# Another queue order in the feed-forward part of an attention and feed-forward layer on eight cores

## The chip, the cores and the metric

The kernel runs on all 8 cores of one Trainium2 chip. Each core works on its own 2048 rows (two sequences of 1024 tokens) and exchanges nothing with the others. The time is that of the slowest core, in microseconds (us) of the device. A core has five engines that run their own queues in order and meet only through semaphores: TensorE (PE; its weight loads stand apart as PEld), VectorE (DVE), ScalarE (ACT), GpSimd (POOL) and SyncE (SP), which issues all DMAs here.

## What is computed

The reference, cut to what matters, in float32, for x of 16 x 1024 x 512:

```
q, k, v = split(x @ Wqkv.T + bqkv)
q, k = rope(rmsnorm(q, gq)), rope(rmsnorm(k, gk))
qf, kf = relu(q), relu(k)                      # 16 heads of 32
vk = einsum('bhlp,bhld->bhpd', [v, 1], kf)     # sums over the sequence
res = einsum('bhpd,bhld->bhlp', vk, qf)
attn = res[..., :-1] / (res[..., -1:] + 1e-6)
y = layernorm(x + rmsnorm(attn @ Wout.T + bout, gout))
prev = y one token earlier (zeros ahead of a sequence)
r = sigmoid((mu_r * y + (1 - mu_r) * prev) @ W_r.T)
u = square(relu((mu_k * y + (1 - mu_k) * prev) @ W_k.T))
out = layernorm(y + r * (u @ W_v.T))
```

## The kernel before

A core's rows are 16 tiles of 128. Every large matrix product is made of three products of rounded parts: the high part of each factor is rounded to a faster format on ACT, and the low part is the rest, subtracted on DVE or POOL (the operations named _high and _low).

The program runs through 33 slots `s`, and each engine has its own list of steps for each slot. The order within an engine is the order in which the lists are written. Nothing is scheduled automatically. Slots 0 to 15 make keys, queries and values, tile by tile. The rest of the attention follows nine slots behind: in slot s it works on tile n = s - 9 (`attn_tile`) and ends tile m = s - 10 (`tail_tile`). From slot 16 on the feed-forward part works on blocks of two tiles: block b has a first slot (s = 16 + 2b) and a second one. So in slots 16 to 25 both parts run side by side, and slots 26 to 31 hold the feed-forward part alone.

The steps that matter, by engine, with their lines in the profile:

- ACT: `q_high` (L697), `o_bias` (L606, puts the bias into the bank of the output product), `o_squares` (L602, squares of the output product, summed), `y_write` (L745, writes y from h_sum), `z_write` (L745, writes the result), `gate_of` (L741, sigmoid), `key_act` (L731 to L736), `before_part` (L713), `mixed_high` (L725).
- DVE: `o_norm` (L985, scales the output product into h_sum and frees its bank), `q_low` (L979, the last read of the transposed queries), `q_denominator` (L954 to L966), `q_scale` (L973), `h_stats` and `z_stats` (both L990 and L992), `y_transpose` (L1002), `mixed` (L1011, blends a token with the one before, one 128-column chunk each), `mixed_low` (L1019), `key_low` (L1024), `gated` (L1031, gate times value product).
- POOL: `o_rms` (L1205, L1208), `residual` (L1214), `inverse_std` and `mean_shift` (L1219, L1222, L1227; small steps, once for y and once for z), `z_residual` (L1244), its own `mixed_low` for the receptance (L1255), `token_before` (L1240).
- TensorE, in a first slot: transposes of the queries, key product, output product, receptance product. In a second slot: transposes, value product, receptance product, output product, value product.

What ties them: o_squares feeds o_rms, o_rms feeds o_norm, o_norm feeds residual, residual feeds h_stats, h_stats feeds the small steps for y, and these feed y_write. gated feeds z_residual, that z_stats, that the small steps for z, and these z_write. y has to be transposed for the next products: `y_transpose` turns 32 x 32 blocks into the buffer `y_blocks`, of which there is one; SP copies it out in four DMAs (`y_mid`, L303) and later back (L318). Ahead of it DVE waits for the four copies of the tile before:

```
                dve.wait_ge(a_yw, t + 1)
                need(dve, y_out, 16 * GROUPS * t)
```

Of the kernel before, what the change touches and what calls it, by code (L numbers as in the profile page):

```python
# [51 lines left out]
def postnorm_layer(nc, x, x_T, w_kqv, b_kqv, g_kq, w_out, b_out, g_out, w_ffn, mu_rk,  # L52
# [12 lines left out]
    BT = 2  # L65
# [44 lines left out]
    with ctx:  # L110
# [474 lines left out]
        def _(act):  # L585
# [230 lines left out]
            for s in range(MIX_START, SLOTS - 1):  # L816
# [26 lines left out]
                elif not second:  # L843
# [7 lines left out]
                    key_act(b, 1)  # L851
                    if m is not None:
                        y_write(m)
                    if n is not None:
                        o_squares(n)
                    z_write(BT * b - 1)
                    gate_of(BT * b)
                else:
# [7 lines left out]
                    if b + 1 < BLOCKS:  # L866
                        mixed_high(b + 1, 0)
                        for i in range(KC, KC + 2):
                            before_part(b + 1, i)
                        mixed_high(b + 1, 1)  # L870
                        for i in range(KC + 2, 2 * KC):
                            before_part(b + 1, i)
                    if m is not None:
                        y_write(m)
                    if n is not None:
                        o_squares(n)
# [5 lines left out]
        def _(dve):  # L882
# [218 lines left out]
            for s in range(MIX_START, SLOTS):  # L1101
# [24 lines left out]
                elif not second:  # L1126
# [4 lines left out]
                    gated(BT * b - 1)  # L1131
                    if s - Y_LAG < TILES:
                        y_transpose(s - Y_LAG)
                    if n is not None and n + 1 < TILES:
                        q_denominator(n + 1)
                    key_low(b, 0)
                    if n is not None and n + 1 < TILES:
                        q_scale(n + 1)
                    if m is not None:
                        h_stats(m)  # L1140
                    z_stats(BT * b - 1)
                    key_low(b, 1)
                else:
                    if m is not None:
                        o_norm(m)
                    if n is not None:
                        q_low(n)
                        if n + 1 < TILES:
                            q_denominator(n + 1)
                            q_scale(n + 1)  # L1150
# [10 lines left out]
                    if m is not None:  # L1161
                        h_stats(m)
# [11 lines left out]
        def _(pool):  # L1174
# [103 lines left out]
            for s in range(MIX_START, SLOTS):  # L1278
# [16 lines left out]
                elif not second:  # L1295
                    mixed_low(b, 0)
                    if m is not None:
                        residual(m)
                    mixed_low(b, 1)
                    z_residual(BT * b - 1)  # L1300
                    if m is not None:
                        inverse_std(0, m, d_mv, p_ve, p_is)
                        mean_shift(0, m, p_is, p_sh)
                    inverse_std(1, BT * b - 1, d_zm, p_zv, p_zi)
                    mean_shift(1, BT * b - 1, p_zi, p_zh)
                else:
                    if m is not None:
                        o_rms(m)
# [66 lines left out]
```

## Time and profile before

| what | us |
|---|---|
| median of three runs | 377.22 (376.41 to 378.45) |
| the profiled execution | 376.0 |
| its span, first to last instruction, slowest core | 374.2 (all cores 372.4 to 374.2) |
| TensorE busy | 347.8 (93%) |
| DVE busy | 269.1 (72%) |
| ACT busy | 227.8 (61%) |
| POOL busy | 191.6 (51%) |

The busy time counts overlapping matrix products in full, so 93% doesn't mean that TensorE is at its peak. In a list of one engine in order of time, each row has its start, its duration, the operation with the names out<-in, and in brackets the time that the engine stood idle before it and whose work ended that. A duration contains the time for which an operation was held after its start. The names are those of buffers: many tiles lie in one buffer `area`, so the line tells the step.

### The profile page before, as it was taken

What the parts mean: (1) busy time and instruction counts of PE and PEld (TensorE: products, weight loads), DVE (VectorE), ACT (ScalarE), POOL (GpSimd) and SP (SyncE); (2) the same over time, 40 slices, a digit from 0 to 9 for tenths busy, and PEclk for the clock granted to TensorE, in tenths of its full rate; (3) what the DMA queues carried; (4) which work ended last, traced back from release to release, by engine and by line L of the source; (5) the groups of instructions that cost most, each with busy time, mean ns of one, the idle gap of its engine ahead of it and who ended that gap; (6) DMA issues with size and microseconds to landing.
All of it is one profiled execution on the core that took longest, in us unless ns stands there. A gap on an engine that the chain in (4) does not pass through costs nothing.

```text
span 374.2 us, 6445 instructions; the slowest of 8 cores (372.4 to 374.2 us)
## 1 busy us (share of the span) xinstructions
PE 347.8 (93%) x2159; PEld 282.0 (75%) x2159; DVE 269.1 (72%) x458; ACT 227.8 (61%) x463; POOL 191.6 (51%) x293
## 2 busy tenths in 40 slices
PE   4998999999999999999699999898998998899993
PEld 3676788887688888888568896785876987797973
DVE  2487666545779788987498987987897849673844
ACT  4576655556666566653779475485565677576651
POOL 1026655442336567655834286385474585616253
PEclk9999999999999999999989999999999999999998
DMA  7986110101101221145360152342332434241011
GB/s 192 309 282 173 30 29 30 31 28 56 58 1 58 59 84 30 44 145 98 118 133 2 28 109 64 77 105 70 71 98 59 84 88 96 74 99 43 30 56 56
DMA packets 54945, 30.83 MB, mean 82 GB/s; under 512 B 35584, under 2 KB 44416, under 8 KB 54912
## 3 DMA queue, kind: packets, MB, share of 16 engines
q1 hardware_dynamic: 54912, 30.42, 29.9%
q8 instruction: 17, 0.28, 0.3%
q14 instruction: 16, 0.13, 0.2%
HBM read 22.02 MB, written 8.39 MB: 81 GB/s over the span
## 4 chain that ended last, share of the span: by engine, by line
PE 41%; DVE 21%; issue 16%; POOL 13%; ACT 8%; DVEq 0%; POOLq 0%; ACTq 0%
DVE area L1011 4%; PE psum_k L389 4%; PE psum_k L392 4%; PE psum_k L391 4%; PE psum_v L389 4%; PE psum_q L389 3%; PE psum_q L392 3%; PE psum_q L391 3%; PE psum_v L391 3%; PE psum_v L392 3%; POOL inv_std L1222 3%; DVE stats L990 3%; DVE q_prod L954 2%; POOL area L1244 2%; PE psum_o L389 2%
## 5 line engine op out<-in xcount | busy, mean ns | idle before, releaser
L1179 POOL TENSOR_TENSOR area<-area 128x256 f32<-128x256 f32 x32 | 23.0, 739 | 55.7 <-DVE area L916 55.7
L1219 POOL TENSOR_SCALAR var_eps<-mean_var 128x1 f32<-128x1 f32 x32 | 9.9, 310 | 69.2 <-DVE mean_var L992 66.8
L389 PE MATMUL psum_q<-wa_hi,key_hi 128*128 128x256 f32 x128 | 37.0, 289 | 1.0 <-DVE wa_lo L1019 1.0
L389 PE MATMUL psum_v<-wa_hi,area_r 128*128 128x512 f32 (+1 forms) x92 | 36.9, 401 | 0.0
L391 PE MATMUL psum_q<-wa_lo,key_hi 128*128 128x256 f32 x128 | 36.2, 283 | 0.0
L392 PE MATMUL psum_q<-wa_hi,key_lo 128*128 128x256 f32 x128 | 36.2, 283 | 0.0
L391 PE MATMUL psum_v<-wa_lo,area_r 128*128 128x512 f32 (+1 forms) x92 | 35.5, 386 | 0.0
L392 PE MATMUL psum_v<-wa_hi,area_r 128*128 128x512 f32 (+1 forms) x92 | 35.4, 385 | 0.0
L1011 DVE SCALAR_TENSOR_TENSOR area<-area,mu 128x256 f32<-128x256 f32 x64 | 30.6, 533 | 4.4 <-ACT area L713 4.4
L745 ACT ACTIVATE y<-h_sum,shift,inv_std 128x512 f32<-128x512 f32 x16 | 13.1, 819 | 31.7 <-POOL shift L1227 31.7
L725 ACT ACTIVATE wa_hi<-area 128x512 fp32r<-128x512 f32 x32 | 19.6, 627 | 19.6 <-DVE area L1011 19.6
L389 PE MATMUL psum_o<-fold_hi,qT_hi 128*128 128x512 f32 x64 | 25.8, 403 | 6.0 <-ACT psum_o L606 6.0
L389 PE MATMUL psum_k<-wa_hi,area_r 128*128 128x512 f32 x64 | 26.5, 414 | 5.1 <-DVE wa_lo L886 3.7
L1244 POOL TENSOR_TENSOR area<-area,y 128x512 f32<-128x512 f32 x15 | 22.8, 1517 | 14.3 <-DVE area L1031 14.3
L1214 POOL TENSOR_TENSOR h_sum<-h_sum,x_res 128x512 f32<-128x512 f32 x16 | 22.0, 1376 | 14.3 <-DVE h_sum L985 14.3
L1179 POOL TENSOR_TENSOR q_ring<-area 128x256 f32<-128x256 f32 x32 | 24.5, 786 | 9.3 <-DVE area L916 9.3
L389 PE MATMUL psum_k<-wa_hi 128*128 128x512 f32 x64 | 25.6, 400 | 3.3 <-POOL wa_lo L1255 3.3
L713 ACT ACTIVATE area<-area,mu_rest 128x256 f32<-128x256 f32 x64 | 27.9, 499 | 0.0
L985 DVE SCALAR_TENSOR_TENSOR h_sum<-psum_o,rms,gain_o 128x512 f32<-128x512 f32 x16 | 12.0, 751 | 20.3 <-POOL rms L1208 20.3
L389 PE MATMUL psum_q<-wa_hi,area_r 128*128 128x512 f32 x64 | 25.8, 403 | 0.7 <-DVE wa_lo L886 0.7
L1024 DVE TENSOR_TENSOR area_r<-area,area_r 128x512 fp32r<-128x512 f32 x16 | 17.2, 1076 | 12.7 <-ACT area L736 12.7
L389 PEld LDWEIGHTS psum_q<-wa_hi,key_hi 128*128 128x128 f32 x128 | 24.5, 191 | 1.7 <-issue 1.6
(171 smaller groups left out, 1082.5 us busy)
## 6 DMA issues: line engine op xcount, KB each, us to landing
area<-x_T SPq DMA_DIRECT2D x16, 256.0 KB, 2.8
x_res<-x SPq DMA_DIRECT2D x16, 256.0 KB, 2.8
y_mid<-y_blocks SPq DMA_DIRECT2D x64, 64.0 KB
area<-y_mid SPq DMA_DIRECT2D x64, 64.0 KB, 2.8
out<-area SPq DMA_DIRECT2D x15, 256.0 KB, 2.1
y<-w_kqv SPq DMA_DIRECT2D x8, 256.0 KB, 7.2
y<-w_ffn SPq DMA_DIRECT2D x6, 256.0 KB, 8.8
q_ring<-w_kqv SPq DMA_DIRECT2D x4, 256.0 KB, 9.6
```

Of the source, the lines that this page charges most:

```text
L389: nc.tensor.matmul(psum, lhs_hi(c), rhs_hi(c), start=(c == 0 and not onto), stop=False, skip_group_check=onto)
L391: nc.tensor.matmul(psum, lhs_hi(c), rhs_lo(c), start=False, stop=False, skip_group_check=onto)
L392: last = nc.tensor.matmul(psum, lhs_lo(c), rhs_hi(c), start=False, stop=(c == KC - 1), skip_group_check=onto)
L713: nc.scalar.activation((mix_k, mix_r)[i // KC][:, c], yT[:, b % 2, c, 0:BLK], ACT.Copy, scale=mu_rest[:, 1 - i // KC, c:c + 1]).then_inc(a ...
L725: nc.scalar.activation(hi[:, c:c + 2], mix[:, c:c + 2], ACT.Copy).then_inc(a_m, 1)
L745: nc.scalar.activation(dst, src, ACT.Identity, bias=shift[:, place, n:n + 1], scale=inv_std[:, place, n:n + 1]).then_inc(done, 1)
L985: nc.vector.scalar_tensor_tensor(out=h_sum[:, n % 2, :], in0=psum_o[:, :], scalar=rms[:, n, SO:SO + 1], in1=gain_o[:, :], op0=ALU.mult, op ...
L1011: nc.vector.scalar_tensor_tensor(out=mix, in0=yT[:, b % 2, c, 1:BLK + 1], scalar=mu[:, 1 - i // KC, c:c + 1], in1=mix, op0=ALU.mult, op1=A ...
L1024: nc.vector.tensor_tensor(uT_lo[:, 2 * i:2 * i + 2], act_u[:, i], f32(uT_hi[:, 2 * i:2 * i + 2]), ALU.subtract).then_inc(d_ul, 1)
L1179: last = nc.gpsimd.tensor_tensor(parts[0][:, :, side], parts[1][:, :, side], parts[2][:, :, 1 - side], ALU.add)
L1214: nc.gpsimd.tensor_tensor(h_sum[:, n % 2, :], h_sum[:, n % 2, :], x_res[:, n % 2, :], ALU.add) \
L1244: nc.gpsimd.tensor_tensor(z[:, t % 2, :], z[:, t % 2, :], y[:, t % Y_RING, :], ALU.add).then_inc(p_z, 1)
```

## The change

No operation is added, removed or altered; steps change places in the lists of ACT, DVE and POOL, from slot 17 on. TensorE's order stays. SP's list stays as well, but its copies out follow y_transpose.

```diff
@@ ScalarE, first slots (and likewise in second slots)
+                    if n is not None:
+                        o_squares(n)
                     if m is not None:
                         y_write(m)
-                    if n is not None:
-                        o_squares(n)
                     z_write(BT * b - 1)
                     gate_of(BT * b)
@@ VectorE, first slots
                     gated(BT * b - 1)
+                    if n is not None and n + 1 < TILES:
+                        q_denominator(n + 1)
+                        q_scale(n + 1)
+                    key_low(b, 0)
+                    if m is not None:
+                        h_stats(m)
+                    key_low(b, 1)
+                    z_stats(BT * b - 1)
                     if s - Y_LAG < TILES:
                         y_transpose(s - Y_LAG)
-                    if n is not None and n + 1 < TILES:
-                        q_denominator(n + 1)
-                    key_low(b, 0)
-                    if n is not None and n + 1 < TILES:
-                        q_scale(n + 1)
-                    if m is not None:
-                        h_stats(m)
-                    z_stats(BT * b - 1)
-                    key_low(b, 1)
@@ VectorE, second slots
                         if n + 1 < TILES:
                             q_denominator(n + 1)
-                            q_scale(n + 1)
+                    if m is not None:
+                        h_stats(m)
+                    if n is not None and n + 1 < TILES:
+                        q_scale(n + 1)
                     if s - Y_LAG < TILES:
                         y_transpose(s - Y_LAG)
...
                         mixed(b + 1, 2)
                         mixed(b + 1, 3)
-                    if m is not None:
-                        h_stats(m)
@@ GpSimd
                     mixed_low(b, 0)
+                    mixed_low(b, 1)
                     if m is not None:
                         residual(m)
-                    mixed_low(b, 1)
                     z_residual(BT * b - 1)
                     if m is not None:
                         inverse_std(0, m, d_mv, p_ve, p_is)
                         mean_shift(0, m, p_is, p_sh)
+                    if tail_tile(s + 1) is not None:
+                        o_rms(tail_tile(s + 1))
                     inverse_std(1, BT * b - 1, d_zm, p_zv, p_zi)
                     mean_shift(1, BT * b - 1, p_zi, p_zh)
                 else:
-                    if m is not None:
+                    if b == 0:
                         o_rms(m)
```

ACT in slots 20 and 21 before, from the end of key_act on: y_write, o_squares, z_write, gate_of, q_high.

```order
L736 ACTIVATE area<-area 128x512
L745 ACTIVATE y<-h_sum,shift,inv_std 128x512
L602 ACTIVATE squares,sum_sq<-psum_o 128x512
L745 ACTIVATE area<-area,shift,inv_std 128x512
L741 ACTIVATE area<-psum_k 128x512
L697 ACTIVATE qT_hi<-psum_t 128x512
```

The same place now:

```order
L736 ACTIVATE area<-area 128x512
L602 ACTIVATE squares,sum_sq<-psum_o 128x512
L745 ACTIVATE y<-h_sum,shift,inv_std 128x512
L745 ACTIVATE area<-area,shift,inv_std 128x512
L741 ACTIVATE area<-psum_k 128x512
L697 ACTIVATE qT_hi<-psum_t 128x512
```

o_squares moved ahead of y_write. POOL in the same two slots before, from the first mixed_low to o_rms; the small steps L1219, L1222 and L1227 stand once for y and once for z:

```order
L1255 TENSOR_TENSOR wa_lo<-area,wa_hi 128x2x256
L1214 TENSOR_TENSOR h_sum<-h_sum,x_res 128x512
L1255 TENSOR_TENSOR wa_lo<-area,wa_hi 128x2x256
L1244 TENSOR_TENSOR area<-area,y 128x512
L1219 TENSOR_SCALAR var_eps<-mean_var 128x1
L1222 TENSOR_TENSOR inv_std<-var_eps,half 128x1
L1227 TENSOR_SCALAR shift<-mean_var,inv_std 128x1
L1219 TENSOR_SCALAR var_eps<-mean_var 128x1
L1222 TENSOR_TENSOR inv_std<-var_eps,half 128x1
L1227 TENSOR_SCALAR shift<-mean_var,inv_std 128x1
L1205 TENSOR_SCALAR mean_sq<-sum_sq 128x1
L1208 TENSOR_TENSOR rms<-mean_sq,half 128x1
```

And now:

```order
L1255 TENSOR_TENSOR wa_lo<-area,wa_hi 128x2x256 x2
L1214 TENSOR_TENSOR h_sum<-h_sum,x_res 128x512
L1244 TENSOR_TENSOR area<-area,y 128x512
L1219 TENSOR_SCALAR var_eps<-mean_var 128x1
L1222 TENSOR_TENSOR inv_std<-var_eps,half 128x1
L1227 TENSOR_SCALAR shift<-mean_var,inv_std 128x1
L1205 TENSOR_SCALAR mean_sq<-sum_sq 128x1
L1208 TENSOR_TENSOR rms<-mean_sq,half 128x1
L1219 TENSOR_SCALAR var_eps<-mean_var 128x1
L1222 TENSOR_TENSOR inv_std<-var_eps,half 128x1
L1227 TENSOR_SCALAR shift<-mean_var,inv_std 128x1
```

residual moved behind the second mixed_low, and o_rms moved between the small steps for y and those for z. DVE in slots 26 and 27 before, from gated on (the attention part is over):

```order
L1031 TENSOR_TENSOR area<-psum_v,area 128x512
L1002 STREAM_TRANSPOSE y_blocks<-y 128x4x4x32
L1024 TENSOR_TENSOR area_r<-area,area_r 128x512
L990 BN_STATS stats<-area 128x6
L992 BN_AGGR mean_var<-stats 128x2
L1024 TENSOR_TENSOR area_r<-area,area_r 128x512
L1002 STREAM_TRANSPOSE y_blocks<-y 128x4x4x32
L1011 SCALAR_TENSOR_TENSOR area<-area,mu 128x256 x4
```

And now:

```order
L1031 TENSOR_TENSOR area<-psum_v,area 128x512
L1024 TENSOR_TENSOR area_r<-area,area_r 128x512 x2
L990 BN_STATS stats<-area 128x6
L992 BN_AGGR mean_var<-stats 128x2
L1002 STREAM_TRANSPOSE y_blocks<-y 128x4x4x32 x2
L1011 SCALAR_TENSOR_TENSOR area<-area,mu 128x256 x4
```

The first slot's y_transpose moved to the end of its slot, where the second slot's follows it, and the two key_low stand together.

## Rows read from the trace of the kernel before

**Rows 1.** Stages: window length, busy us of PE, PEld, DVE, ACT, POOL, clock, DMA.

```profile
230.00:256.00 26.00, 23.90 (x129) 19.53 (x127) 22.09 (x38) 15.82 (x32) 15.70 (x23) 1.00 0.33 82
326.00:344.00 18.00, 17.22 (x99) 15.06 (x98) 11.47 (x19) 11.38 (x22) 8.13 (x12) 1.00 0.32 74
```

**Rows 2.** DVE in order of time, slots 19 to 21; first q_prod's earlier durations.

```profile
L954 DVE SCALAR_TENSOR_TENSOR q_prod<-q_ring,k_sum x8: 646/664/1005, 95.5 to 167.7; 128x512 f32<-128x512 f32 x8
...
232.94 0.69 DVE L979 TENSOR_TENSOR qT_lo<-psum_t,qT_hi 128x512 fp32r<-128x512 f32 x1
233.54 1.25 DVE L954 SCALAR_TENSOR_TENSOR q_prod<-q_ring,k_sum 128x512 f32<-128x512 f32 x1
...
241.43 1.67 DVE L1011 SCALAR_TENSOR_TENSOR area<-area,mu 128x256 f32<-128x256 f32 x4
244.29 0.70 DVE L990 BATCH_NORM_STATS2 stats<-area 128x6 f32<-128x512 f32 x1 [1.19 <-POOL area L1244]
...
245.12 0.75 DVE L985 SCALAR_TENSOR_TENSOR h_sum<-psum_o,rms,gain_o 128x512 f32<-128x512 f32 x1
...
250.38 1.55 DVE L1024 TENSOR_TENSOR area_r<-area,area_r 128x512 fp32r<-128x512 f32 x1
251.86 1.78 DVE L973 SCALAR_TENSOR_TENSOR q_scaled<-q_ring,den 128x512 f32<-128x512 f32 x1
...
258.35 0.75 DVE L985 SCALAR_TENSOR_TENSOR h_sum<-psum_o,rms,gain_o 128x512 f32<-128x512 f32 x1 [2.49 <-POOL rms L1208]
259.16 0.69 DVE L979 TENSOR_TENSOR qT_lo<-psum_t,qT_hi 128x512 fp32r<-128x512 f32 x1
```

**Rows 3.** POOL in order of time, the same slots.

```profile
232.96 1.29 POOL L1214 TENSOR_TENSOR h_sum<-h_sum,x_res 128x512 f32<-128x512 f32 x1 [0.72 <-DVE h_sum L985]
...
247.14 1.30 POOL L1255 TENSOR_TENSOR wa_lo<-area,wa_hi 128x512 fp32r<-128x512 f32 x1 [0.60 <-ACT wa_hi L725]
...
251.35 1.73 POOL L1244 TENSOR_TENSOR area<-area,y 128x512 f32<-128x512 f32 x1
...
255.52 0.46 POOL L1227 TENSOR_SCALAR shift<-mean_var,inv_std 128x1 f32<-128x1 f32 x1
...
257.04 0.27 POOL L1227 TENSOR_SCALAR shift<-mean_var,inv_std 128x1 f32<-128x1 f32 x1
...
257.76 0.55 POOL L1208 TENSOR_TENSOR rms<-mean_sq,half 128x1 f32<-128x1 f32 x1
```

**Rows 4.** ACT in order of time, the same slots.

```profile
251.00 0.61 ACT L736 ACTIVATE area<-area 128x512 f32<-128x512 f32 x1
...
256.74 0.58 ACT L602 ACTIVATE squares<-psum_o 128x512 f32<-128x512 f32 x1
...
257.34 0.82 ACT L745 ACTIVATE area<-area,shift,inv_std 128x512 f32<-128x512 f32 x1
```

**Rows 5.** DVE in order of time, slots 24 and 25.

```profile
297.56 0.75 DVE L985 SCALAR_TENSOR_TENSOR h_sum<-psum_o,rms,gain_o 128x512 f32<-128x512 f32 x1
...
314.63 0.68 DVE L1031 TENSOR_TENSOR area<-psum_kv,area 128x512 f32<-128x512 f32 x1
```

**Rows 6.** DVE in order of time, slot 27.

```profile
326.40 0.71 DVE L1002 STREAM_TRANSPOSE y_blocks<-y 128x512 f32<-128x512 f32 x1 [0.63 <-DMA y_mid<-y_blocks]
328.64 1.69 DVE L1011 SCALAR_TENSOR_TENSOR area<-area,mu 128x256 f32<-128x256 f32 x4 [1.52 <-ACT area L713]
...
331.68 0.69 DVE L1019 TENSOR_TENSOR wa_lo<-area,wa_hi 128x512 fp32r<-128x512 f32 x1 [0.63 <-ACT wa_hi L725]
...
332.89 2.70 DVE L1011 SCALAR_TENSOR_TENSOR area<-area,mu 128x256 f32<-128x256 f32 x4
```

**Rows 7.** POOL in order of time, slots 27 and 28.

```profile
333.06 1.46 POOL L1244 TENSOR_TENSOR area<-area,y 128x512 f32<-128x512 f32 x1 [6.06 <-DVE area L1031]
...
342.96 0.58 POOL L1219 TENSOR_SCALAR var_eps<-mean_var 128x1 f32<-128x1 f32 x1 [1.46 <-DVE mean_var L992]
```

**Rows 8.** SP in order of time, slot 26: the four copies out of tile 14.

```profile
321.35 2.35 SPq L303 DMA_DIRECT2D y_mid<-y_blocks  x4
```

More of the change, by code:

```diff
@@ L872, in _ @@
                             before_part(b + 1, i)
+                    if n is not None:
+                        o_squares(n)
                     if m is not None:
                         y_write(m)
-                    if n is not None:
-                        o_squares(n)
                     gate_of(BT * b + 1)
```

## The prediction

> **What bounds the kernel now.** I read the busy time by stage first [rows 1]. Between 204 and 308 us the last attention tiles and the first feed-forward blocks share the engines, and TensorE is busy 23.90 of 26.00 us, VectorE (DVE) 22.09: nobody is full. After that, in the pure feed-forward stage, TensorE has 17.22 of 18.00 and DVE 11.47. The clock is 1.00 (2.4 GHz) in both, so the clock is no term here. Next I read each engine in order of time over one double slot, which is one first (even) slot and one second (odd) slot [rows 2 to 4].
>
> Write F for the start of o_norm in a first slot and Q for the start of q_low in a second slot. Before, Q is 14.04 us after F (259.16 - 245.12) and the next F 12.18 us after Q (245.12 - 232.94): 26.22 us together [rows 2]. DVE stands still twice in it: 2.49 us ahead of the second slot's o_norm, and 1.19 us ahead of z_stats [rows 2]. The 2.49 end a chain. h_stats ends late on DVE, POOL's shift for y ends at 255.98, y_write follows on ScalarE (ACT), o_squares only then at 256.74 though key_act was done at 251.61, POOL's rms ends at 258.31 and o_norm starts at 258.35 [rows 2 to 4]. The change goes at this chain. A second chain runs beside it and ends at the same time: POOL's second shift (for z) ends at 257.31, z_write starts at 257.34, then gate_of, q_high, and q_low at 259.16 [rows 2 to 4]. So q_low follows z_write by 1.82 us.
>
> **Who shares with whom.** DVE operations with two SBUF inputs and POOL's adds shut each other out. q_prod takes 0.66 us in the attention stage, but 1.25 us when it starts while residual runs (232.96 to 234.25) [rows 2, 3]. A blocked DVE operation ends about 0.56 us after the add (q_scale 253.64, z_residual 253.08); a blocked add ends about 1.15 us after the DVE operation (253.08 against key_low's 251.93) [rows 2, 3]. The four mixed take 1.67 us alone and 2.70 us when z_residual slips in between them [rows 2, 6, 7]: 1.03 us of DVE's time.
>
> The Trainium skill ("SBUF — State Buffer", section "SBUF: two separate sides") calls this shared port pair an exclusive lock, which whoever starts first holds for the whole instruction while the other fully blocks. Taken at its word, an add between two mixed costs DVE all of its 1.29 us and not 1.03, so my sum would be 0.26 us later in each of three double slots, some 0.8 us in all. The row shows 1.03, and I keep it.
>
> **First slots (16 to 24 in steps of two), from F.** The order of the port is what counts, since POOL now has both mixed_low ahead of residual. q_prod has y_transpose's old place, starts at 1.86, and gets the port before the first mixed_low, which is ready at 2.02 (247.14 - 245.12) [rows 2, 3]. q_prod ends at 2.55, mixed_low at 3.72, the second mixed_low (1.26 after) at 4.98. q_scale, blocked, ends at 5.53, residual 1.15 later at 6.68, key_low 0.56 later at 7.24, h_stats with its second step at 8.04, z_residual at 8.39, the second key_low at 8.95. POOL then does the inverse and the shift for y until 10.0; before it was 10.86 (255.98 - 245.12) [rows 2, 3]. o_squares runs on ACT at about 6.5, when key_act is through (251.61 - 245.12) [rows 2, 4]: TensorE has the output product queued right behind the key product that key_act works on. So o_rms follows at once, some 0.87 us (rms alone takes 0.55 [rows 3]), and o_norm may start at 10.9 and not at 13.23. That wait goes. But o_rms now stands ahead of the inverse and the shift for z: they end some 1.25 later (1.33 before, 255.98 to 257.31) at 12.1, before 12.19. z_write, gate_of and q_high follow as ever, and q_low starts at 12.1 + 0.03 + 1.82 = 13.94. **The wait of 2.49 us moves from o_norm to q_low, and the slot gains 0.1 us, not 2.4.**
>
> **Second slots (19, 21, 23), from Q.** residual runs while DVE waits, so q_prod starts free: minus 0.6. h_stats goes ahead of q_scale, so the shift for y and z_residual come early, and the idle 1.19 ahead of z_stats goes. In its place z_residual now falls between the mixed: plus 1.03. mixed_high for the second pair is then 0.2 late and mixed_low waits for it: plus 0.15. Sum: -0.6 - 1.19 + 1.03 + 0.15 = -0.6, so F follows Q by 11.55. Slot 17 has the old residual beside q_prod and gains nothing. Up to the start of o_norm in slot 24 (297.56 before [rows 5]): two slots at the start -0.15, slots 19 and 20, 21 and 22 -0.73 each, slot 23 -0.63, together **-2.24 us**. The unknown here is who gets the port at each turn: one turn is 0.56 to 1.29 us. From both sides: nothing gained or some 0.5 us lost in each slot if POOL's row of adds ends later, up to 2.1 us gained in each double slot (26.00 - 23.90 of TensorE [rows 1]) if q_low doesn't wait.
>
> **y_transpose.** It writes one buffer, y_blocks, and must wait until the four copies of the tile before have landed. The copies start at 321.35 and y_transpose of the next tile starts at 326.40, after a wait of 0.63 for them: 5.05 us [rows 6, 8]. In the full double slots y_transpose ends a first slot at 10.4 after F and stands at Q + 4.0 = 17.9 in the second: 7.5 us, and nothing waits. At the end it is another matter.
>
> Slots 24 and 25, counted from o_norm at 297.56: there is no q_denominator any more. Both mixed_low and residual run from 2.02 to 5.75 on POOL, the first key_low ends at 6.31, z_residual at 7.46, the second key_low at 8.02, z_stats until 8.75, and only then y_transpose, until 9.45. Its copies land at 9.45 + 0.05 + 5.05 = 14.55. In slot 25 o_norm is early (10.0) and h_stats, which waits for residual, is through at 13.5, but y_transpose waits until 14.55 and ends its issue at 15.17. From the first mixed to gated it is 3.64 us in slot 27 (328.64 to 331.68, and 0.60 for one such step as from 232.94 to 233.54) [rows 2, 6]; with the inputs ready I take 3.5. So gated starts at 18.7; before it was 17.07 (314.63) [rows 5]: **+1.63 us**.
>
> Slots 26 and 27: now the transposes of tiles 14 and 15 stand directly behind each other on DVE, with mixed behind the second. Tile 14 follows z_stats and ends at about 326.4 on the clock of before, the copies land at 331.5, and the first mixed starts at 332.1 and not at 328.64 [rows 6]. gated follows 3.5 later at 335.6, before 332.28 (331.68 + 0.60): **+3.32 us**. In this stage nothing takes it up: mixed, gated, z_residual, z_stats, POOL's shift, z_write, gate_of and the next mixed are one closed chain, and TensorE waits for it.
>
> Slots 28 and 29: key_low goes ahead of z_stats, which ends 0.6 later, but POOL's first small step, 0.58 us at 342.96 with key_low beside it, then runs free (a shift that runs free takes 0.27) [rows 3, 7]. By 0.6 less some 0.35 the shift comes 0.24 later: **+0.24 us**. In slot 30 the same is off the end's path.
>
> **Sum.** -2.24 + 1.63 + 3.32 + 0.24 = +2.95. The profiled execution took 376.0 (span 374.2 and 1.8 around it), the three runs have their median at 377.22, 1.2 above. On the profiled one that gives 378.95, on the median **380.2 us**.
>
> **Rivals.**
> The gain comes in full (the other side). If q_low did not wait for z_write, each of the three and a half double slots would gain up to TensorE's 2.1 us, 7.4 in all; with +5.2 from the end that is -2.2: 375.0. It decides where POOL's shift for z ends sooner than about 11 us after F. For it: both waits of DVE are on its path. Against it: POOL's adds and small steps fill its time from 2.0 to 12.1 without a gap. Chance 0.14.
>
> The transposes don't wait: if the copies landed before DVE is there (under 2 us, not 5.05), 3.32 and most of 1.63 would go and the kernel would be at about 375.1. For it only that the copies of 321.35 had a store of 256 KB just ahead; against it that the wait is there before the change, too. Chance 0.06.
>
> POOL's row of adds ends later than I have it, by one more turn of the port in each first slot: nothing gained or 0.5 lost in each double slot, 382.4 to 384. Chance 0.14.
>
> Half: the first part gains twice what I give it, 378. Chance 0.08.
>
> My forecast has the remaining 0.58. A measurement of this kernel tells some 0.5% (1.9 us) from no change, so slower begins at 379.1. Of the 0.58 I put 0.44 above that and 0.14 below. Slower: 0.44 + 0.14 = 0.58. Same: 0.14 + 0.08 = 0.22. Faster: 0.14 + 0.06 = 0.20. The range from 375.0 to 383.0 leaves out the upper half of the third rival and the lower half of the first two.
>
> **What would show it.** In the trace after, DVE's waits ahead of o_norm for POOL's rms must be small, and about as much must stand ahead of q_low, for ACT. POOL's z_residual of a second slot must lie between two mixed, and the wait ahead of z_stats be gone. The double slot must be about 25.5 us. y_transpose must show about 1 us of wait for its copies in slot 25 and about 5 in slot 27. The stage from slot 28 on must keep 17.7 to 17.9 us for two slots. The prediction is wrong if the double slot falls under 24.5, or if the last two transposes don't wait.

## The result, and the profile after

The changed kernel takes 380.36 us (median of five runs, 379.87 to 381.02), the kernel before 377.22 (376.41 to 378.45). The ratio is 1.0081 with a 95% interval of 1.0058 to 1.0105: slower by 0.8%. The profiled execution took 381.02, the span of its slowest core (core 5) is 379.2, and the other cores have 376.1 to 378.0. One thing on the figures further down: where e5, e6, e7, e8 and e9 were timed beside each other, four of the eight cores had a granted clock near 0.88, with the kernel before as well, so their figure is the median span of the other four cores (of each run, then over the runs; one run of e5, with all eight cores there, is left out), to be held against the same figure of the kernel before, 374.5 (374.0 to 375.2 in 22 runs).

Stages of the changed kernel, core 5: window, its length, busy us of PE, PEld, DVE, ACT and POOL, clock, DMA share and GB/s. The second window holds slots 27 and 28, one us later than in [rows 1].

```profile
231.00:257.00 26.00, 24.66 (x132) 20.95 (x131) 22.16 (x40) 16.63 (x33) 16.54 (x25) 0.96 0.35 82
327.00:345.00 18.00, 14.34 (x84) 12.30 (x83) 8.98 (x18) 9.88 (x20) 6.22 (x11) 1.00 0.38 88
```

In the shared stage little is different from [rows 1]. In the other one TensorE has lost: 14.34 us busy of 18.00, before 17.22.

VectorE (DVE) of the changed kernel, slots 19 to 21, in order of time: start, duration, line, operation, names, and in brackets the idle time before it and whose work ended that. These answer to [rows 2].

```profile
231.53 0.75 DVE L985 SCALAR_TENSOR_TENSOR h_sum<-psum_o,rms,gain_o 128x512 f32<-128x512 f32 x1 [0.48 <-POOL rms L1208]
234.68 0.69 DVE L979 TENSOR_TENSOR qT_lo<-psum_t,qT_hi 128x512 fp32r<-128x512 f32 x1 [2.40 <-ACT qT_hi L697]
235.28 0.68 DVE L954 SCALAR_TENSOR_TENSOR q_prod<-q_ring,k_sum 128x512 f32<-128x512 f32 x1
...
239.09 0.84 DVE L1011 SCALAR_TENSOR_TENSOR area<-area,mu 128x256 f32<-128x256 f32 x2
...
240.45 1.91 DVE L1011 SCALAR_TENSOR_TENSOR area<-area,mu 128x256 f32<-128x256 f32 x2
...
245.25 0.69 DVE L990 BATCH_NORM_STATS2 stats<-area 128x6 f32<-128x512 f32 x1
...
246.07 0.73 DVE L985 SCALAR_TENSOR_TENSOR h_sum<-psum_o,rms,gain_o 128x512 f32<-128x512 f32 x1
...
256.87 0.75 DVE L985 SCALAR_TENSOR_TENSOR h_sum<-psum_o,rms,gain_o 128x512 f32<-128x512 f32 x1 [0.48 <-POOL rms L1208]
```

o_norm waits 0.48 where it waited 2.49, and q_low waits 2.40 where it waited for nothing. The 1.19 ahead of z_stats (L990 at 245.25) are gone, and q_prod (L954) takes 0.68 and not 1.25. In return the two mixed at 240.45, with POOL's z_residual between them, take 1.91, against 0.84 for the two ahead of it. The double slot from o_norm to o_norm is 256.87 - 231.53 = 25.34, before 26.22. The granted clock of 0.96 in this stage, before 1.00 (2.4 GHz), is no term in it: in e5 below, which has the same order in these slots, the double slot takes 25.37 at a clock of 1.00 (core 2, second session).

GpSimd (POOL): z_residual between the two mixed, then the first slot that begins at F = 246.07, to be read against [rows 3].

```profile
240.62 1.46 POOL L1244 TENSOR_TENSOR area<-area,y 128x512 f32<-128x512 f32 x1 [0.96 <-DVE area L1031]
...
248.08 2.93 POOL L1255 TENSOR_TENSOR wa_lo<-area,wa_hi 128x512 fp32r<-128x512 f32 x2 [0.59 <-ACT wa_hi L725]
250.97 1.74 POOL L1214 TENSOR_TENSOR h_sum<-h_sum,x_res 128x512 f32<-128x512 f32 x1
252.67 1.73 POOL L1244 TENSOR_TENSOR area<-area,y 128x512 f32<-128x512 f32 x1
...
255.79 0.26 POOL L1227 TENSOR_SCALAR shift<-mean_var,inv_std 128x1 f32<-128x1 f32 x1
...
256.28 0.55 POOL L1208 TENSOR_TENSOR rms<-mean_sq,half 128x1 f32<-128x1 f32 x1
...
257.89 0.26 POOL L1227 TENSOR_SCALAR shift<-mean_var,inv_std 128x1 f32<-128x1 f32 x1
```

ScalarE (ACT) in the same slot, against [rows 4].

```profile
252.47 0.58 ACT L602 ACTIVATE squares<-psum_o 128x512 f32<-128x512 f32 x1
...
256.09 0.82 ACT L745 ACTIVATE y<-h_sum,shift,inv_std 128x512 f32<-128x512 f32 x1 [2.94 <-POOL shift L1227]
258.19 0.82 ACT L745 ACTIVATE area<-area,shift,inv_std 128x512 f32<-128x512 f32 x1 [1.29 <-POOL shift L1227]
...
259.40 0.59 ACT L697 ACTIVATE qT_hi<-psum_t 128x512 fp32r<-128x512 f32 x1
```

o_squares (L602) runs at 252.47, ahead of y_write, and rms is ready at 256.83. But the shift for z ends at 258.15, z_write starts at 258.19, and q_high ends only just ahead of q_low at 260.02.

DVE from slot 24 on, against [rows 5, 6].

```profile
296.76 0.73 DVE L985 SCALAR_TENSOR_TENSOR h_sum<-psum_o,rms,gain_o 128x512 f32<-128x512 f32 x1
...
309.51 0.69 DVE L990 BATCH_NORM_STATS2 stats<-h_sum 128x6 f32<-128x512 f32 x1 [1.95 <-POOL h_sum L1214]
...
311.85 0.71 DVE L1002 STREAM_TRANSPOSE y_blocks<-y 128x512 f32<-128x512 f32 x1 [1.43 <-DMA y_mid<-y_blocks]
...
315.95 0.68 DVE L1031 TENSOR_TENSOR area<-psum_kv,area 128x512 f32<-128x512 f32 x1
...
327.13 0.70 DVE L1002 STREAM_TRANSPOSE y_blocks<-y 128x512 f32<-128x512 f32 x1
332.91 0.71 DVE L1002 STREAM_TRANSPOSE y_blocks<-y 128x512 f32<-128x512 f32 x1 [5.08 <-DMA y_mid<-y_blocks]
...
337.02 0.69 DVE L1031 TENSOR_TENSOR area<-psum_kv,area 128x512 f32<-128x512 f32 x1
...
355.04 0.69 DVE L1031 TENSOR_TENSOR area<-psum_kv,area 128x512 f32<-128x512 f32 x1
```

SyncE (SP), the issues of the copies out of y_blocks, against [rows 8].

```profile
306.36 2.32 SPq L303 DMA_DIRECT2D y_mid<-y_blocks  x4
...
327.86 2.35 SPq L303 DMA_DIRECT2D y_mid<-y_blocks  x4
```

y_transpose (L1002) now waits 1.43 in slot 25 and 5.08 in slot 27, both times for the copies out of its only buffer, which were issued from 306.36 and from 327.86 on.

Where the time went, from o_norm(7) in slot 17, where the change begins, to last_write (L1058). Each number is a difference of two starts on DVE, core 3 before and core 5 after (the slowest of each).

| stretch | before | after | difference | forecast |
|---|---|---|---|---|
| o_norm(7), slot 17, to o_norm(14), slot 24 | 91.65 | 88.84 | -2.81 | -2.24 |
| to gated of slot 25 | 17.07 | 19.19 | +2.12 | +1.63 |
| to gated of slot 27 | 17.66 | 21.07 | +3.41 | +3.32 |
| to gated of slot 29 | 17.69 | 18.02 | +0.33 | +0.24 |
| to last_write | 21.10 | 21.07 | -0.03 | 0 |
| sum | 165.17 | 168.19 | +3.02 | +2.95 |

The medians differ by 380.36 - 377.22 = 3.14. The spans of the two profiled cores differ by 5.0; the 2.0 that the table leaves over lie ahead of o_norm(7) (207.92 against 205.91), where the two programs are alike and where the cores of one execution lie as far apart (204.1 to 205.9 before, 205.2 to 207.9 after).

### The profile page after: what moved, and what is told of

It reads as the page before. It is cut to its first block, busy times and chain, and to the rows that moved or that the text cites. A ratio compares the mean times of both kernels' runs of the same rounds, so it can differ in the third digit from the quotient of the medians.

```text
span 379.2 us, 6445 instructions; the slowest of 8 cores (376.1 to 379.2 us)
## 1 busy us (share of the span) xinstructions
PE 353.3 (93%) x2159; PEld 289.1 (76%) x2159; DVE 269.2 (71%) x458; ACT 228.4 (60%) x463; POOL 188.5 (50%) x293
## 4 chain that ended last, share of the span: by engine, by line
PE 44%; DVE 20%; POOL 10%; issue 9%; ACT 8%; DMA 4%; SPq 3%; DVEq 0%; ACTq 0%; POOLq 0%
DVE area L1011 7%; PE psum_v L389 4%; PE psum_k L389 4%; PE psum_k L391 4%; PE psum_k L392 4%; PE psum_q L389 4%; PE psum_q L392 4%; PE psum_q L391 4%; PE psum_v L391 3%; PE psum_v L392 3%; DVE stats L990 3%; DMA y<-w_kqv 2%; ACT wa_hi L725 2%; PE psum_o L389 2%; PE psum_o L391 2%
## 5 line engine op out<-in xcount | busy, mean ns | idle before, releaser
L1219 POOL TENSOR_SCALAR var_eps<-mean_var 128x1 f32<-128x1 f32 x32 | 9.9, 311 | 57.1 <-DVE mean_var L992 54.6
L389 PE MATMUL psum_v<-wa_hi,area_r 128*128 128x512 f32 (+1 forms) x92 | 37.4, 407 | 0.0
L1011 DVE SCALAR_TENSOR_TENSOR area<-area,mu 128x256 f32<-128x256 f32 x64 | 34.1, 588 | 3.1 <-ACT area L713 3.1
L392 PE MATMUL psum_v<-wa_hi,area_r 128*128 128x512 f32 (+1 forms) x92 | 35.9, 390 | 0.0
L389 PE MATMUL psum_k<-wa_hi,area_r 128*128 128x512 f32 x64 | 27.1, 424 | 3.3 <-DVE wa_lo L886 3.3
L1024 DVE TENSOR_TENSOR area_r<-area,area_r 128x512 fp32r<-128x512 f32 x16 | 18.8, 1172 | 14.3 <-ACT area L736 14.0
L391 PE MATMUL psum_k<-wa_lo,area_r 128*128 128x512 f32 x64 | 26.4, 413 | 0.0
L392 PE MATMUL psum_k<-wa_hi,area_r 128*128 128x512 f32 x64 | 26.2, 409 | 0.0
```

What stands on the lines that cost most here:

```text
L389: nc.tensor.matmul(psum, lhs_hi(c), rhs_hi(c), start=(c == 0 and not onto), stop=False, skip_group_check=onto)
L391: nc.tensor.matmul(psum, lhs_hi(c), rhs_lo(c), start=False, stop=False, skip_group_check=onto)
L392: last = nc.tensor.matmul(psum, lhs_lo(c), rhs_hi(c), start=False, stop=(c == KC - 1), skip_group_check=onto)
L1011: nc.vector.scalar_tensor_tensor(out=mix, in0=yT[:, b % 2, c, 1:BLK + 1], scalar=mu[:, 1 - i // KC, c:c + 1], in1=mix, op0=ALU.mult, op1=A ...
L1024: nc.vector.tensor_tensor(uT_lo[:, 2 * i:2 * i + 2], act_u[:, i], f32(uT_hi[:, 2 * i:2 * i + 2]), ALU.subtract).then_inc(d_ul, 1)
L1219: nc.gpsimd.tensor_scalar(var_eps[:, place, n:n + 1], mean_var[:, place, n, 1:2], LN_EPS, None, ALU.add).then_inc(eps_added, 1)
```

## The experiments

Theory: the loss is the wait of y_transpose for its buffer, at the two places where no attention work fills the time; and the gain of the shared slots stays small because q_low has taken o_norm's place behind z_write. Rivals: the loss comes from other moved steps (h_stats, key_low), and the early steps of the shared slots are worth nothing or more than the traces show.

**e1 and e2: y_transpose back, for one tile or two.** e1 is the changed kernel with the y_transpose of slot 26 behind gated, as it was; e2 has that of slot 24 there as well (`s >= 24`).

```diff
                     gated(BT * b - 1)
+                    if s - Y_LAG < TILES and (s == 26):
+                        y_transpose(s - Y_LAG)
...
-                    if s - Y_LAG < TILES:
+                    if s - Y_LAG < TILES and not (s == 26):
                         y_transpose(s - Y_LAG)
```

> The changed kernel with one step put back: the y_transpose of slot 26 stands again behind gated, as before, and all else stays. My theory: it is the distance of the last two transposes that costs, the one buffer y_blocks being still on its way out. DVE then no longer waits 5 us ahead of the y_transpose of slot 27, the stretch from gated of slot 25 to gated of slot 27 falls from about 21.0 back to about 17.7, and the time goes from 380.4 to about 377.0. Rival: the end of the kernel is longer because key_low now stands ahead of z_stats; then putting the transpose back gains under 1 us, about 379.6 or more.

> The changed kernel with the y_transpose of slots 24 and 26 back behind gated. My theory: the wait for copies in slot 25 (1.4 us ahead of y_transpose) goes too, and gated of slot 25 comes 17.1 after o_norm of slot 24 and not 19.1; so 2.0 us more than with slot 26 alone: about 375.0. Rival: in slot 25 it is h_stats that holds DVE, since it stands right behind o_norm and waits for residual; then putting the transpose back gains under 1 us more, 376.2 or above.

e1 took 376.94, ratio to before 0.9996 (0.9983 to 1.0009); e2 375.87, ratio 0.9961 (0.9949 to 0.9974). One line in one slot is worth 3.4 us (380.36 - 376.94), the whole loss. In e1 the stretch to gated of slot 27 is 331.09 - 313.06 = 18.03 and its y_transpose waits 0.36. The second line brought 1.07, where 2.0 was expected. In the traces (core 0 of each) the stretch to gated of slot 25 goes from 313.06 - 294.01 = 19.05 in e1 to 313.07 - 295.46 = 17.61 in e2, still 0.54 over before. y_transpose no longer waits there, but h_stats, now ahead of the mixed, still stands 1.97 for the residual, as these two rows of DVE in slot 25 of e2 show (core 0).

```profile
305.43 0.75 DVE L985 SCALAR_TENSOR_TENSOR h_sum<-psum_o,rms,gain_o 128x512 f32<-128x512 f32 x1 [1.10 <-POOL rms L1210]
308.15 0.69 DVE L990 BATCH_NORM_STATS2 stats<-h_sum 128x6 f32<-128x512 f32 x1 [1.97 <-POOL h_sum L1216]
```

**e3: the order of the change, with a second buffer.** Tiles 13 and 15 are transposed into q_prod, which the attention no longer uses by then, with a semaphore of their own; no step moves.

```diff
+        def y_place(t):
+            if t in (LAST - 2, LAST):
+                return q_prod[:, :].rearrange("p (j w) -> p j w", j=GROUPS), y_out2, (t - (LAST - 2)) // 2
+            return y_blocks[:, :, :], y_out, min(t, LAST - 2)
...
-                need(dve, y_out, 16 * GROUPS * t)
+                blocks, left, count = y_place(t)
+                need(dve, left, 16 * GROUPS * count)
```

> The changed kernel in its own order, but the transposes of tiles 13 and 15 (slots 25 and 27) write into another buffer, q_prod, whose last use is in slot 23; they have a semaphore of their own. So no transpose of slots 24 to 27 waits for the copies of the one just ahead. My theory: the cost is the wait for the buffer and not the place of the step, so this gives the same as putting both transposes back: about 375.0, and no wait of DVE for DMA in slots 25 and 27. Rival: the place itself costs (the late copies come back late for the next blocks); then the time stays above 378.

It took 375.50, ratio 0.9957 (0.9941 to 0.9974). DVE of e3 in slots 25 and 27, core 0:

```profile
308.86 0.68 DVE L1011 STREAM_TRANSPOSE q_prod<-y 128x512 f32<-128x512 f32 x1
...
324.12 0.69 DVE L1011 STREAM_TRANSPOSE y_blocks<-y 128x512 f32<-128x512 f32 x1
324.73 0.67 DVE L1011 STREAM_TRANSPOSE q_prod<-y 128x512 f32<-128x512 f32 x1
327.30 1.69 DVE L1020 SCALAR_TENSOR_TENSOR area<-area,mu 128x256 f32<-128x256 f32 x4 [1.90 <-ACT area L721]
```

The two transposes stand back to back without a wait, and mixed starts at 327.30, when ACT has its input, and not 6.4 us behind the first transpose. So it was the one buffer and not the place: the late place costs nothing once the buffer is doubled.

**e4: the kernel before, with only the y_transpose of first slots moved behind z_stats and key_low.**

```diff
-                    if s - Y_LAG < TILES:
-                        y_transpose(s - Y_LAG)
                     if n is not None and n + 1 < TILES:
                         q_denominator(n + 1)
...
                     z_stats(BT * b - 1)
                     key_low(b, 1)
+                    if s - Y_LAG < TILES:
+                        y_transpose(s - Y_LAG)
```

> The kernel before with one part of the change alone: y_transpose of the first slots moves to the end of its slot, behind key_low. My theory: it costs some 3.4 us in slot 27 and some 2 us in slot 25, as in the changed kernel, and in slots 18 to 24 h_stats starts 0.6 us sooner, which may give back up to 0.6 in each of four. So 380.2 to 382.6, above the changed kernel or level with it. Rival: the loss of the changed kernel comes from the other moves; then this stays at 377.2 or under.

It took 382.60, ratio 1.0147 (1.0127 to 1.0166), the upper end of what was expected: alone, the move costs the full price, and of the 0.6 us that I had hoped for in each shared double slot next to nothing came (o_norm(7) to o_norm(14) is 91.55, before 91.65). DVE of e4 in slot 20, core 0, shows why:

```profile
250.39 1.82 DVE L1024 TENSOR_TENSOR area_r<-area,area_r 128x512 fp32r<-128x512 f32 x1 [0.91 <-ACT area L736]
...
258.63 0.75 DVE L985 SCALAR_TENSOR_TENSOR h_sum<-psum_o,rms,gain_o 128x512 f32<-128x512 f32 x1 [1.88 <-POOL rms L1208]
```

q_denominator ends sooner, but key_low (L1024) follows it and now stands 0.91 for key_act. In the change q_scale stands there and fills that time. The 0.61 by which o_norm waits less (1.88, not 2.49) are y_transpose's own time, which now lies in that wait.

**e5: the gain of the shared slots alone.** The changed kernel, with y_transpose back in slots 24 and 26 (as e2) and z_stats ahead of the second key_low again where the attention is over.

```diff
...
                     if m is not None:
                         h_stats(m)
-                    key_low(b, 1)
+                        key_low(b, 1)
                     z_stats(BT * b - 1)
+                    if m is None:
+                        key_low(b, 1)
```

> The changed kernel with the y_transpose of slots 24 and 26 back behind gated and, where the attention is over, the old order of key_low and z_stats: what is left of the change is the order within the slots that attention and feed-forward share. My theory: this part gains 2.8 us on its own against the kernel before, so about 374.4, with double slots of 25.3 us. Rival: the shared slots gain because the later part starts from another state, and putting the end back loses it again; then about 377.

> The kernel e5 once more, on another chip, since in its first run one half of the chip was disturbed in every run of every kernel. Theory: the change without the early transposition of tiles 12 and 14 and without the new place of key_low where the attention is over keeps the gain of the shared slots (o_norm(7) to o_norm(14) 88.87 in its first trace, 91.65 before) and loses some 0.5 in slot 25 (17.60 against 17.07): 2.2 below before, 375.0 (374.5 to 375.6). Rival, the shared slots' gain doesn't reach the end: 376.5 to 377.5.

In two sessions of eight runs each the four cores had 372.4 and 372.5, 2.1 below before. On core 2 of the second, o_norm(7) to o_norm(14) is 295.60 - 206.71 = 88.89, gated follows after 17.60, and the next two stretches are 17.66 each: the shared slots give 2.8, slot 25 takes back 0.5, and with z_stats ahead of key_low the 0.33 of each late double slot are gone. In the traces that is also what separates e5 from e2, whose late stretches are 18.03 and 18.01.

**e6: q_high ahead of y_write.** e5, with the q_high that DVE's q_low waits for moved, on ACT, from the head of the second slot to the first slot, behind o_squares. So it is no longer behind z_write.

```diff
                     if n is not None:
                         o_squares(n)
+                        if n + 1 < TILES:
+                            q_high(n + 1)
                     if m is not None:
                         y_write(m)
...
-                    if n is not None:
+                    if n is not None and b == 0:
                         q_high(n)
```

> The same with one more move on ACT: in first slots q_high of the next tile stands right behind o_squares, ahead of y_write, z_write and gate_of. My theory: in the changed kernel DVE waits 2.4 us ahead of q_low only because q_high is queued behind z_write, which waits for POOL's small steps for z. With q_high early q_low follows o_norm at once, from Q - F = 13.95 to about 11.6, and the double slot goes from 25.3 to 23.5 to 24.2, where TensorE becomes the limit: 368.5 to 370.5. Rival: q_low waits in truth for TensorE's transposes, which come late; then q_high moves by under 0.5 us and the time stays within 1 us of the version without this move.

> The kernel e6 once more, on another chip: e5 with ScalarE's q_high of the next tile ahead of y_write, in the first slots. Theory: the wait of 2.40 at q_low was ScalarE's order alone. In e6's first trace a double slot took 23.16 where e5's took 25.35, with TensorE busy 23.18 of 23.18, and o_norm(7) to o_norm(14) 82.66 where e5's took 88.87; after that both are alike. So 6.2 below e5: 368.8 (368.0 to 370.0). Rival, the first trace showed an advantage of the half of the chip that was not disturbed: over 371.

The four cores had 366.5 in the first session and 366.2 in the second (eight runs, 365.3 to 366.7; e5 beside it 371.9 to 373.1): 6.3 below e5 and 8.3 below before. DVE of the second session, core 2:

```profile
229.72 0.75 DVE L987 SCALAR_TENSOR_TENSOR h_sum<-psum_o,rms,gain_o 128x512 f32<-128x512 f32 x1 [0.49 <-POOL rms L1214]
230.39 0.68 DVE L981 TENSOR_TENSOR qT_lo<-psum_t,qT_hi 128x512 fp32r<-128x512 f32 x1
...
242.12 0.73 DVE L987 SCALAR_TENSOR_TENSOR h_sum<-psum_o,rms,gain_o 128x512 f32<-128x512 f32 x1
...
252.95 0.75 DVE L987 SCALAR_TENSOR_TENSOR h_sum<-psum_o,rms,gain_o 128x512 f32<-128x512 f32 x1 [0.49 <-POOL rms L1214]
253.62 0.68 DVE L981 TENSOR_TENSOR qT_lo<-psum_t,qT_hi 128x512 fp32r<-128x512 f32 x1
```

ACT of the same slot, and the stage:

```profile
252.44 0.60 ACT L697 ACTIVATE qT_hi<-psum_t 128x512 fp32r<-128x512 f32 x1 [2.47 <-PE psum_t L470]
252.93 0.81 ACT L745 ACTIVATE y<-h_sum,shift,inv_std 128x512 f32<-128x512 f32 x1
```

```profile
252.95:276.19 23.24, 23.24 (x130) 19.99 (x129) 22.27 (x39) 16.17 (x34) 16.54 (x23) 1.00 0.37 91
```

q_low follows o_norm without a wait; the 2.40 are gone, o_norm's wait for rms stays at 0.49, and the double slot is 252.95 - 229.72 = 23.23. The theory holds: q_low's wait was the order of ACT's queue and not the lateness of TensorE's transposes, though q_high now waits 2.47 for them and ends only 0.6 ahead of q_low.

By its row TensorE is busy for all of the double slot. That its own work is now the limit is not shown. The row of before had 23.90 for about the same products [rows 1], more than the whole double slot now takes, so such a busy time holds more than work. VectorE is busy for 22.27 of the 23.24 as well, and the chain of work that ends with the next o_norm runs over VectorE, GpSimd and ScalarE, without a matrix product.

**e9: the same move of q_high in the kernel before.**

```diff
+                    if n is not None and n + 1 < TILES:
+                        q_high(n + 1)
                     if m is not None:
                         y_write(m)
                     if n is not None:
                         o_squares(n)
...
-                    if n is not None:
+                    if n is not None and b == 0:
                         q_high(n)
```

> The kernel before with the same move of q_high alone (ahead of y_write in the first slots), without any part of the change. Theory: in before it is o_norm that waits (2.49 for o_rms) and q_low follows without a wait, so an earlier q_high has nothing to shorten: 377.2 (376.6 to 377.8), the double slot 26.2 as it was. Rival, the early q_high is worth its 6 us by itself, with or without the change: 371 to 372.

The four cores had 374.6 (374.0 to 374.8, 11 runs), those of the kernel before 374.5. DVE, core 0:

```profile
232.45 0.75 DVE L987 SCALAR_TENSOR_TENSOR h_sum<-psum_o,rms,gain_o 128x512 f32<-128x512 f32 x1 [2.49 <-POOL rms L1210]
...
258.69 0.75 DVE L987 SCALAR_TENSOR_TENSOR h_sum<-psum_o,rms,gain_o 128x512 f32<-128x512 f32 x1 [2.50 <-POOL rms L1210]
```

o_norm waits 2.50 as ever, and the double slot is 258.69 - 232.45 = 26.24. In the first slot, from o_norm to q_low, it is 14.04 before, 13.95 with the change, 259.36 - 245.44 = 13.92 in e9 and 253.62 - 242.12 = 11.50 in e6. Before, two chains ended together: taking away either one gives 0.1, taking away both 2.5. The other 0.8 of the 0.9 that the change gains in a double slot lie in the second slot and don't come from these chains.

**e7: o_rms behind the small steps for z.** e5, with o_rms moved so that the shift for z no longer waits for it.

```diff
-                    if tail_tile(s + 1) is not None:
-                        o_rms(tail_tile(s + 1))
                     inverse_std(1, BT * b - 1, d_zm, p_zv, p_zi)
                     mean_shift(1, BT * b - 1, p_zi, p_zh)
+                    if tail_tile(s + 1) is not None:
+                        o_rms(tail_tile(s + 1))
```

> As the version with the shared order only, but POOL's o_rms in first slots stands behind the small steps for z and not ahead of them. My theory: z_write, gate_of, q_high and q_low come 0.75 us sooner, o_norm 1.3 us later but still ahead of q_low; so 0.75 us less in each of three to four double slots, 371.6 to 372.2. Rival: o_norm is the one that counts (it frees the bank of the output product for TensorE); then later o_norm costs and the time rises above 374.4.

The four cores had 371.5 (371.3 to 372.0), 0.8 below e5 in the same hours, and the double slot is 255.58 - 230.64 = 24.94 on core 0, 0.4 less than e5's and about half of what was expected:

```profile
230.64 0.75 DVE L985 SCALAR_TENSOR_TENSOR h_sum<-psum_o,rms,gain_o 128x512 f32<-128x512 f32 x1 [1.82 <-POOL rms L1212]
231.67 0.69 DVE L979 TENSOR_TENSOR qT_lo<-psum_t,qT_hi 128x512 fp32r<-128x512 f32 x1 [0.28 <-ACT qT_hi L697]
232.28 1.03 DVE L954 SCALAR_TENSOR_TENSOR q_prod<-q_ring,k_sum 128x512 f32<-128x512 f32 x1
...
243.42 0.73 DVE L985 SCALAR_TENSOR_TENSOR h_sum<-psum_o,rms,gain_o 128x512 f32<-128x512 f32 x1
...
255.58 0.75 DVE L985 SCALAR_TENSOR_TENSOR h_sum<-psum_o,rms,gain_o 128x512 f32<-128x512 f32 x1 [1.82 <-POOL rms L1212]
256.61 0.69 DVE L979 TENSOR_TENSOR qT_lo<-psum_t,qT_hi 128x512 fp32r<-128x512 f32 x1 [0.28 <-ACT qT_hi L697]
```

From o_norm to q_low the slot has become 256.61 - 243.42 = 13.19, the 0.75 shorter that were expected (13.95 after the change). But o_norm comes late now, with q_low right behind it, so residual on POOL falls beside q_prod again (1.03, not 0.68), and the way from q_low to the next o_norm is 243.42 - 231.67 = 11.75, where it was 11.39. Half of the gain goes there. Slot 25 takes back some more: from o_norm(7) to o_norm(14) e7 has 87.58 and e5 88.85 (core 0 of each, same session), but to gated of slot 25 18.37 and 17.59, since o_norm of slot 25 comes 1.33 later. The order of the change, o_norm early and q_low late, had this good side.

**e8: e6 with h_stats of slot 25 back behind the last two mixed.**

```diff
-                    if m is not None:
+                    if m is not None and n is not None:
                         h_stats(m)
...
                         mixed(b + 1, 3)
+                    if m is not None and n is None:
+                        h_stats(m)
```

> e6 with h_stats of slot 25 back behind the last two mixed, where it stood before. Theory: the 0.55 that slot 25 lost against before (o_norm(14) to gated 17.62 in e6, 17.07 before) is VectorE standing at h_stats for the residual of GpSimd; with mixed ahead of it that time is filled: 0.5 below e6, 368.3. Rival, slot 25's end is set by o_norm's own wait for o_rms (1.10 in e6) and then nothing changes: equal to e6 within 0.2.

> e8 once more, for the time of the whole chip. Theory: on the four undisturbed cores of the first run the median core took 365.3 where the kernel before took 374.5, that is 9.2 less; with all eight cores undisturbed that gives 377.2 - 9.2 = 368.0 (367.0 to 369.0). Where one half of the chip stays at a granted clock of 0.88, TensorE alone sets that half's time (386 to 388), whatever the order, and the whole time shows nothing of it.

On the four cores it had 365.3 (364.9 to 365.9), 0.85 below e6 in the same hours. Timed once more, over all eight cores, it took **368.65 us (367.68 to 369.55), against 377.48 for the kernel before: ratio 0.9752 (0.9723 to 0.9781)**. That is the fastest version here, with everything of the change but the steps named in e5 and e8, and one more move. DVE of slot 25, core 3:

```profile
301.54 0.75 DVE L987 SCALAR_TENSOR_TENSOR h_sum<-psum_o,rms,gain_o 128x512 f32<-128x512 f32 x1 [1.09 <-POOL rms L1216]
302.21 0.70 DVE L1004 STREAM_TRANSPOSE y_blocks<-y 128x512 f32<-128x512 f32 x1
304.60 1.69 DVE L1013 SCALAR_TENSOR_TENSOR area<-area,mu 128x256 f32<-128x256 f32 x4 [1.69 <-ACT area L713]
306.20 0.69 DVE L992 BATCH_NORM_STATS2 stats<-h_sum 128x6 f32<-128x512 f32 x1
...
308.25 0.68 DVE L1033 TENSOR_TENSOR area<-psum_kv,area 128x512 f32<-128x512 f32 x1
```

h_stats (L992) follows mixed without a wait, and the stretch from o_norm(14) (291.56) to gated is 16.69, 0.9 less than e6's 17.60 and less than the 17.07 of before. I had expected 0.5; the wait of 1.96 ahead of h_stats was worth more than the difference from before told.

## Why the prediction was right, and where it was off

380.2 was forecast and 380.36 measured, inside the range of 375.0 to 383.0; the sum of the terms was +2.95 and came out at +3.02. The two figures are closer than the terms are, since two misses cancel: that is luck. For the profiled execution the sum gave 378.95, and it took 381.02; this miss is the 2.0 ahead of o_norm(7), which no step of the change explains.

- **The wait moves from o_norm to q_low.** As forecast: 2.49 to 0.48, and 0 to 2.40. From F = 246.07 the shift for y ends at 9.98 (forecast 10.0), rms at 10.76 (10.9), the shift for z at 12.08 (12.1), q_low starts at 13.95 (13.94). That it was a queue order that held q_low, and not a full engine, was argued then and is shown by e6; that each chain alone is worth little is shown by the change on one side and e9 on the other.
- **The shared slots.** -2.24 forecast, -2.81 measured: mis-sized by 0.57. The two slots at the start, up to q_low of slot 19, gave -0.27 (234.68 - 207.92 against 232.94 - 205.91), where -0.15 stood; the two double slots after that -0.88 and -0.87, where -0.73 stood; slot 23 -0.79, where -0.63 stood. Most of the miss lies on the way from q_low to o_norm, forecast at 11.55 and measured at 246.07 - 234.68 = 11.39, before 12.18. From start to start the rows split these -0.79: q_prod -0.57 (-0.60 forecast), the four mixed with the wait behind them -1.28 (-1.19), the two mixed with z_residual between them +1.04 (+1.03), mixed_low +0.21 (+0.15), and -0.19 in the small steps between, which the forecast had left out. So the terms of the forecast were right to 0.1, and what it left out made the miss.
- **The price of a turn of the port.** z_residual between the mixed (1.03 forecast) cost 1.91 - 0.84 = 1.07. The Trainium skill ("SBUF — State Buffer", section "SBUF: two separate sides") has the loser of the shared ports blocked for the whole instruction; taken as all of the add's 1.29, that is more than the 1.07 of this trace. The rows don't rule a full block out, though. Where one engine takes over from the other, their records overlap: q_scale, 0.69 alone (236.04 before), ends 0.56 after z_residual, and an add, 1.29 alone, ends 1.15 after key_low. Two such places make an estimated 0.27, and 1.29 less 0.27 is 1.02, close to the 1.03 and the 1.07.
- **Slot 25.** +1.63 forecast, +2.12 measured: mis-sized by 0.49. The copies took 311.85 - 306.36 = 5.49 from their first issue to y_transpose, and I had carried over the 5.05 of slot 26 [rows 6, 8]. I had h_stats through at 13.5 and hidden under that wait, and hidden it was (309.51 + 0.91 - 296.76 = 13.66). But it is a loss of its own: by e2 0.54 remain when y_transpose is moved back, and by e8 they go when h_stats stands behind the mixed.
- **Slot 27.** +3.32 forecast, +3.41 measured, with copies of 332.91 - 327.86 = 5.05, exactly the row of before. e1 and e3 show both that this wait is the loss and that the single buffer is its cause.
- **Slots 28 to 31.** +0.24 forecast up to gated of slot 29, +0.33 measured; e5, with z_stats ahead of key_low again, has 17.66. The same in slot 30 (369.06 - 355.04 = 14.02, before 13.68) is made up behind it (376.11 - 369.06 = 7.05, before 7.42): off the end's path, as forecast.
- **The rivals.** The full gain of the shared slots didn't come, because POOL's shift for z ended at 12.08 after F and not before 11; e6 shows that it was there to be had, and that it was larger than I had put it: 3.0 in a double slot and not up to 2.1, and from o_norm(7) to o_norm(14) 9.1 less than before (288.70 - 206.12 = 82.58 against 91.65), where I had 7.4. The bound was read off TensorE's busy time (26.00 - 23.90 [rows 1]), which is no bound. The half rival, twice the gain, would have been -4.48 in the shared slots, where -2.81 came. That the transposes wouldn't wait, and that POOL's adds would take one more turn, are ruled out by the rows above.

Open: what limits the shared stage once q_high is early. TensorE and VectorE are both busy for nearly all of it, and no run separates them.

## What to carry to other kernels

When an engine's wait is to be taken away, list everything else that ends at the same time: here two chains ended within 0.8 us of each other, and taking away the first alone was worth 0.1 of the 2.5 us that both were worth in a first slot. A step that is moved along one queue moves its DMAs as well; with a single buffer, look for the places where the next use comes sooner than those DMAs take, first where the work that used to lie between has run out. And an order that suits the full stage needn't suit its ends: three of the moved steps cost time where the attention had run out, and a condition on the slot kept the gain without the loss.

## What was not expected

- With q_high early, the double slot of the shared stage takes 23.2 us, less than the 23.9 for which TensorE had shown busy before, and the whole kernel (e8) is 2.5% faster than before, though the change that it builds on is slower by 0.8%.
- Four issues take SP 2.3 us of the 5.05 to 5.49 that the four copies need, so over two fifths of the time for which the buffer is taken goes into issuing them.
